# Two accumulators and one wide product in the first layer's neighbour sums

**Profiler page.** The page is one execution under the profiler, slowest core; times in us unless marked ns, Lnnn a source line. Parts: engine busy times, 40 slices in busy tenths (PEclk is TensorE's granted clock), DMA queues, the critical chain, the costliest instruction groups (busy, mean ns, idle before and its releaser), DMA issues. The chain is left out here.

```text
span 5893.4 us, 77412 instructions
## 1 busy us (share of the span) xinstructions
PE 2626.5 (45%) x19172; PEld 2083.5 (35%) x19172; DVE 3058.5 (52%) x8516; ACT 2071.0 (35%) x5988; POOL 3243.3 (55%) x3364
## 2 busy tenths in 40 slices
PE   4345344354353354343334444444444444545442
PEld 3234233233233233233222434434343443434342
DVE  8345455364364464453336555555555555555557
ACT  4233333333333333333343333333333333333333
POOL 4364554654644654654645555555555555555554
PEclk8556556566566565565557666666666666666665
DMA  3222322322322322322324333333333333333333
GB/s 95 63 73 56 80 72 52 86 54 62 84 56 63 83 60 66 82 59 65 86 48 123 101 102 103 100 105 101 103 102 100 105 101 103 100 102 104 100 105 63
DMA packets 258610, 496.15 MB, mean 84 GB/s; under 512 B 73652, under 2 KB 168364, under 8 KB 258189
## 3 DMA queue, kind: packets, MB, share of 16 engines
q0 software_dynamic: 153968, 371.50, 24.8%
q1 hardware_dynamic: 96700, 116.10, 7.4%
q10 hardware_dynamic: 7520, 3.61, 0.2%
HBM read 471.43 MB, written 59.32 MB: 90 GB/s over the span
## 5 line engine op out<-in xcount | busy, mean ns | idle before, releaser
L550 POOL DMA_INDIRECT got<-hk_table,dst x1563 | 1562.3, 1000 | 1350.0 <-PE bank L1024 724.0
L1502 POOL DMA_INDIRECT kv<-kv_table,dst_i x1611 | 1522.5, 945 | 1075.4 <-DVE wv_s L1543 624.1
L782 DVE TENSOR_TENSOR acc<-acc,bank 128x129 f32 x2187 | 634.9, 290 | 1230.3 <-remote 602.2
L1022 PE MATMUL bank<-got,oh 128*128 x2187 | 614.7, 287 | 1336.8 <-DVE acc L782 732.9
L1653 PE MATMUL bank<-q,ohT 128*128 x4833 | 565.8, 271 | 1141.5 <-issue 832.8
L1561 DVE TENSOR_TENSOR acc<-acc,bank 128x136 f32 x1611 | 467.6, 290 | 1141.5 <-remote 1083.8
L1663 PE MATMUL bank<-wv_s,oh_f 128*128 128x136 f32 x3222 | 772.9, 395 | 230.8 <-issue 226.1
L1125 ACT ACTIVATE oh<-away 128x384 bf16<-128x384 bf16 x733 | 383.1, 523 | 1331.6 <-remote 866.7
L1653 PEld LDWEIGHTS bank<-q,ohT 128*128 128x128 bf16 x4833 | 404.2, 121 | 1205.9 <-issue 1167.3
L1022 PEld LDWEIGHTS bank<-got,oh 128*128 128x128 bf16 x2187 | 282.1, 129 | 1518.9 <-issue 1184.3
L1663 PEld LDWEIGHTS bank<-wv_s,oh_f 128*128 128x128 f32 x3222 | 665.7, 285 | 374.4 <-issue 368.7
(11 more groups left out here) (216 smaller groups left out, 3259.3 us busy)
## 6 DMA issues: line engine op xcount, KB each, us to landing
lane_r<-lane_of_slot SPq DMA_DIRECT2D x269, 192.0 KB
slots_by_bin<-sorted_chunk SPq DMA_DIRECT2D x637, 61.0 KB
kv<-kv_table,dst_i POOLq DMA_INDIRECT x1611
got<-hk_table,dst POOLq DMA_INDIRECT x1563
kv_table<-qkv SPq DMA_DIRECT2D x12, 512.0 KB, 2.9
hk_table<-hk POOLq DMA_DIRECT2D x6, 772.0 KB, 5.7
own_part<-oh ACTq DMA_DIRECT2D x24, 128.0 KB, 1.8
out<-o SPq DMA_DIRECT2D x12, 256.0 KB
```

The source lines that it names most:

```text
L550: g.indirect_dma_start(out=got[:, (tile0[k] + t) % RING0, :], out_offset=None, in_=hk_d, in_offset=bass.IndirectOffsetOnAxis(dst0[:, k % 2 ...
L782: v.tensor_tensor(out=o, in0=o, in1=total0(u)[:, i * W0:(i + 1) * W0], op=ALU.add)\
L1022: t.matmul(o, w, low, start=True, stop=False)
L1502: g.indirect_dma_start(out=kv[:, r, i, :], out_offset=None, in_=kv_d, in_offset=bass.IndirectOffsetOnAxis(dst_i[:, t:t + 1], 0))\
```

**Timings so far.**

- median of 3 runs: 5880.16 us (5875.9 to 5883.26)
- the profiled execution: 5895.45 us, span 5893.4 us
- TensorE products, busy: 2626.5 us, 45% of the span
- VectorE, busy: 3058.5 us, 52%
- ScalarE, busy: 2071.0 us, 35%
- GpSimd, busy: 3243.3 us, 55%
- TensorE's granted clock: 0.622 of full speed

**Reference program.**

```python
edge_index = jnp.stack([src, dst])
h = jnp.maximum(_layernorm(x, axis=-1), 0.0)
x = x + _L0_gnn_ref(h, edge_index, L0_gnn_kernel, L0_gnn_bias)
h = jnp.maximum(_layernorm(x, axis=-1), 0.0)
x = x + _L1_gnn_ref(h, edge_index, ...)

def _L0_gnn_ref(x, edge_index, kernel, bias):     # row = src and self, col = dst and self
    msg = x[col] * ew[:, None]                    # weight 1 for an edge, 2 for a node itself
    sums = jax.ops.segment_sum(msg, row, num_segments=n)
    cnt = jax.ops.segment_sum(jnp.ones_like(ew), row, num_segments=n)
    reduced = sums / jnp.maximum(cnt, 1.0)[:, None]
    h = jnp.concatenate([reduced, x], axis=1) @ kernel + bias
    return jax.nn.relu(h)
```

**Patch.** The parts of a row are stored in the order middle, a zero, high, the one, low. One product of 258 columns (middle and zero, high and one) goes into two stretches of a bank, and a second one of 128 columns adds the low part to the first stretch. Each bin has two accumulators, acc2[:, 0] for the first stretch and acc2[:, 1] for the second, and VectorE adds both stretches in one instruction of 2 x 129 columns. As a cut now needs 258 columns, a group is two cuts with a bank for each, so the four banks hold two groups; the one-hots are made two at a time, and VectorE adds a group two turns behind. A sorting step follows every 9/4 groups of two where it followed every 3/2 groups of three. ScalarE clears the second accumulator once before the sums, and VectorE adds the two accumulators at the start of the second layer. The rest of the change finds room in SBUF: temporaries move into the second accumulator's memory, and so do two of the three parts of the second layer's queries.

```diff
@@ -50,15 +50,16 @@
 G = 3
 slot_tiles = lambda k: -(-(min((k + 1) * T * P, N_EDGES) - k * T * P) // P)
 cuts0 = lambda k: slot_tiles(k) + BINS - 1
-groups0 = lambda k: -(-cuts0(k) // G)
-members = lambda k, g: min(G, cuts0(k) - g * G)
-INC = G * groups0(0) + 2
+G0 = 2
+groups0 = lambda k: -(-cuts0(k) // G0)
+members = lambda k, g: min(G0, cuts0(k) - g * G0)
+INC = G0 * groups0(0) + 2
 RING0 = 64
-OHR = 6
+OHR = 8
 OWN = 4
 GLOT = 4
 GSEMS = 18
-LAG0 = 3
+LAG0 = 2
 ROW = 3 * D + 2
 W0 = D + 1
 PAIRS = -(-BINS // 2)
...
@@ -132,9 +133,11 @@
     rstd = sb("rstd", [P, BINS], FP32)
     nbias = sb("nbias", [P, BINS], FP32)
     k0_s = sb("k0_s", [P, 2, D], FP32)
-    wn = sb("wn", [P, 3, D], FP32)
     wT = sb("wT", [P, 3, D], FP32)
-    acc = sb("acc", [P, BINS, W], FP32)
+    acc2 = sb("acc2", [P, 2, BINS, W], FP32)
+    acc, accm = acc2[:, 1, :, :], acc2[:, 0, :, :]
+    spare = accm.rearrange("p n w -> p (n w)")
+    wn = spare[:, 0:3 * D].rearrange("p (a f) -> p a f", f=D)
 
 
     placed = ExitStack()
...
@@ -293,24 +295,29 @@
         cmp = table("cmp", [2, BINS - 1], FP32)
         cuts = table("cuts", [2], FP32)
         lohi = table("lohi", [2], FP32)
-        since = table("since", [INC], FP32)
+        since = table("since", [INC], BF16)
         pick = table("pick", [INC], BF16)
         binT = table("binT", [BLK, JS], BF16)
         negx = table("negx", [2, INC], FP32)
         slot_f = sbp(phase, "slot_f", [1, INC], I32)
         slot_row = sbp(phase, "slot_row", [1, 2, INC], I32)
         bin0_row = sbp(phase, "bin0_row", [1, 2, INC], I32)
-        away = table("away", [2, G, P], BF16)
-        oh0 = table("oh0", [OHR, G, P], BF16)
+        away = table("away", [2, G0, P], BF16)
+        oh0 = table("oh0", [OHR, G0, P], BF16)
         own_s = oh0[:, :, :, :].rearrange("p a b c -> p (a b c)").bitcast(FP32)[:, 0:OWN * 2 * D]\
             .rearrange("p (a b c) -> p a b c", a=OWN, b=2)
         s_oc = sem("s_oc")
         s_ob = sem("s_ob")
         s_ownw = [sem(f"s_ownw{i}") for i in range(OWN)]
-        hn = table("hn", [2, 2, D], FP32)
-        hT = table("hT", [2, 2, P], FP32)
-        rest = table("rest", [4, 2, D], FP32)
-        hk3 = table("hk3", [2 * LOT, ROW], BF16)
+        a = 3 * D
+        hn = spare[:, a:a + 4 * D].rearrange("p (a b f) -> p a b f", a=2, f=D)
+        a += 4 * D
+        hT = spare[:, a:a + 4 * P].rearrange("p (a b f) -> p a b f", a=2, f=P)
+        a += 4 * P
+        rest = spare[:, a:a + 8 * D].rearrange("p (a b f) -> p a b f", a=4, f=D)
+        a += 8 * D
+        hk3 = spare[:, a:a + LOT * ROW].bitcast(BF16).rearrange("p (a r) -> p a r", r=ROW)
+        HI, ONE, LOW = D + 1, 2 * D + 1, 2 * D + 2
 
         reach = oh[:, :, :, :].rearrange("p a b t -> p (a b t)").bitcast(FP32)[:, 0:TT * BINS]\
             .rearrange("p (n m) -> p n m", m=BINS)
...
@@ -391,20 +395,20 @@
 
         group0 = [sum(groups0(i) for i in range(k)) for k in range(CHUNKS + 1)]
         tile0 = [sum(slot_tiles(i) for i in range(k)) for k in range(CHUNKS + 1)]
-        added = [sum(cuts0(i) for i in range(k)) + g * G for k in range(CHUNKS) for g in range(groups0(k))]
+        added = [sum(cuts0(i) for i in range(k)) + g * G0 for k in range(CHUNKS) for g in range(groups0(k))]
         lots_of = lambda k: pieces(slot_tiles(k), GLOT)
         lot0 = [sum(len(lots_of(i)) for i in range(k)) for k in range(CHUNKS + 1)]
         lot_size = [b - a for k in range(CHUNKS) for a, b in lots_of(k)]
         arrived = lambda n: 16 * sum(lot_size[n % GSEMS:n + 1:GSEMS])
-        last_use = lambda k, t: group0[k] + min((t + BINS - 1) // G, groups0(k) - 1)
+        last_use = lambda k, t: group0[k] + min((t + BINS - 1) // G0, groups0(k) - 1)
 
         def where(tile):
             k = max(i for i in range(CHUNKS) if tile0[i] <= tile)
             return k, tile - tile0[k]
 
 
-        step_at = lambda g, n: [i for i in range(n) if 1 + 3 * i // 2 == g]
-        stage_at = lambda n, j: 1 + 3 * n // 2 + 2 * j
+        step_at = lambda g, n: [i for i in range(n) if 1 + 9 * i // 4 == g]
+        stage_at = lambda n, j: 1 + 9 * n // 4 + 3 * j
         turn_groups = lambda k: max(groups0(k - 1) if k else 0,
                                     stage_at(len(pieces(tiles_of(k), PB)), 4) if k < CHUNKS else 0)
         nodes = lambda u: range(2 * u, min(2 * u + 2, BINS))
...
@@ -414,7 +418,7 @@
         assert NEXT + step0[1] >= PAIRS + 5
 
 
-        total0 = lambda u: bank[(5, 6, 7, 3)[u % 4]]
+        total0 = lambda u, i: bank[(5, 6, 7, 3)[u % 2 * 2 + i]][:, 0:2 * W0]
 
         with nc.Block() as block:
             @block.sync
...
@@ -766,7 +769,7 @@
                 regs = {}
 
                 def add(k, g):
-                    i0 = g * G
+                    i0 = g * G0
                     u = group0[k] + g
                     if i0 % REGS == 0:
                         v.wait_ge(s_rows, k + 1)
...
@@ -778,8 +781,8 @@
                     for i in range(members(k, g)):
                         if u or i:
                             v.wait_ge(s_a0, added[u] + i)
-                        o = acc[:, bass.ds(regs[0][(i0 + i) % REGS], 1), 0:W0].rearrange("p a b -> p (a b)")
-                        v.tensor_tensor(out=o, in0=o, in1=total0(u)[:, i * W0:(i + 1) * W0], op=ALU.add)\
+                        o = acc2[:, :, bass.ds(regs[0][(i0 + i) % REGS], 1), 0:W0].rearrange("p l a b -> p (l a) b")
+                        v.tensor_tensor(out=o, in0=o, in1=total0(u, i).rearrange("p (l b) -> p l b", l=2), op=ALU.add)\
                          .then_inc(s_a0, 1)
 
                 def split_rest(u):
...
@@ -1003,25 +1006,24 @@
                             slot_row[0:1, k % 2, i0:i0 + n], engines=[mybir.EngineType.PE], min_val=0,
                             max_val=RING0 - 1, skip_runtime_bounds_check_because="masked to the ring's slots")
                     row = lambda i, a, b: got[:, bass.ds(regs[0][(i0 + i) % REGS], 1), a:b].rearrange("p a b -> p (a b)")
-                    parts = [(row(i, 2 * D, 3 * D + 1), row(i, D, 2 * D), row(i, 0, D)) for i in range(members(k, g))]
+                    parts = [(row(i, 0, LOW), row(i, LOW, LOW + D)) for i in range(members(k, g))]
                     for of_cut in parts:
                         for part in of_cut:
                             t.lower_ap(part)
                     t.wait_ge(s_oh0, u + 1)
 
-                    m = (g * G + G - 1) // GLOT
+                    m = (g * G0 + G0 - 1) // GLOT
                     if m < len(lots_of(k)):
                         n = lot0[k] + m
                         t.wait_ge(s_g[n % GSEMS], arrived(n))
-                    if u >= 4:
-                        t.wait_ge(s_a0, added[u - 3])
+                    if u >= 2:
+                        t.wait_ge(s_a0, added[u - 1])
                     for i in range(members(k, g)):
                         w = oh0[:, u % OHR, i, :]
-                        o = total0(u)[:, i * W0:(i + 1) * W0]
-                        low, mid, high = parts[i]
-                        t.matmul(o, w, low, start=True, stop=False)
-                        t.matmul(o[:, 0:D], w, mid, start=False, stop=False)
-                        ins = t.matmul(o[:, 0:D], w, high, start=False, stop=True)
+                        o = total0(u, i)
+                        mid_and_high, low = parts[i]
+                        t.matmul(o, w, mid_and_high, start=True, stop=False)
+                        ins = t.matmul(o[:, 0:D], w, low, start=False, stop=True)
                     ins.then_inc(s_m0, 1)
 
                 def pair(u):
...
@@ -1115,7 +1117,7 @@
                     if u >= 2:
                         a.wait_ge(s_oh0, u - 1)
                     for i in range(members(k, g)):
-                        n = g * G + i
+                        n = g * G0 + i
                         ins = a.activation(away[:, u % 2, i, :], iota1[:, :], ACT.Abs, scale=1.0,
                                            bias=negx[:, k % 2, n:n + 1])
                     ins.then_inc(s_away, 1)
...
@@ -1154,13 +1156,13 @@
                         if 2 * w % LOT == 0 and 2 * w >= 2 * LOT:
                             a.wait_ge(s_hkw, 16 * (2 * w // LOT - 1))
                         a.activation(acc[:, 2 * w:2 * w + m, 0:D], hk, ACT.Copy, scale=2.0)
-                        a.activation(hk3[:, 2 * w % (2 * LOT):2 * w % (2 * LOT) + m, 0:D], hk, ACT.Copy)\
+                        a.activation(hk3[:, 2 * w % (2 * LOT):2 * w % (2 * LOT) + m, HI:HI + D], hk, ACT.Copy)\
                          .then_inc(s_hi, 1)
                     if 0 <= u - 4 < PAIRS:
                         w = u - 4
                         m = len(nodes(w))
                         a.wait_ge(s_rest, w + 1)
-                        a.activation(hk3[:, 2 * w % (2 * LOT):2 * w % (2 * LOT) + m, D:2 * D],
+                        a.activation(hk3[:, 2 * w % (2 * LOT):2 * w % (2 * LOT) + m, 0:D],
```

(38 more changed lines are left out.)

**After the run.** The edit cost 3.5% of the run time.

The changed kernel takes 6088.5 us (median of 8 runs, 6074.19 to 6104.28) against 5880.73 us for the kernel before (8 runs, 5870.45 to 5895.92). The ratio is 1.0352, 95% interval 1.0336 to 1.0368: 3.5% slower, 207 us.

The account below looks back on a forecast made before the run. The prediction took the first layer's cuts, with TensorE and VectorE handing banks to each other, to set the pace. Its terms, 328 - 120 + 50 + 15 = +273 us, gave about 6150 us, range 5940 to 6400.

Parts of the forecast that it names:

- four terms: Whole kernel: wide add 328, product less -120, shallower pipeline 50, accumulators 15 us; sum +273 us.
- Its sign and its bounds: Whole kernel: slower, chance 0.83, within 5940 to 6400 us.
- the wide add: VectorE's adds of 258 columns: 0.15 us a cut more over 2187 cuts, 328 us, nearly all on the path.
- the gain of the product less: TensorE issues a third less per cut; of about 540 us of issue waits, 120 us given back.
- the shallower pipeline: Two groups of two cuts in flight instead of four of three: estimated 50 us more.
- The rate of 0.45 us a cut: VectorE where sorting steps are interleaved: three adds start 1.36 us before the next three, 0.45 us a cut.
- pauses of one engine reach the other: TensorE and VectorE in the first layer: fewer cuts in flight let pauses through, estimated 50 us.
- register loads, "which stay": TensorE's issue waits, about 540 us over 2900: much is register loads that stay, so only 120 us given back.
- Clearing and joining the accumulators: Clearing and joining accumulators: estimated 15 us more.
- The way to the other side: TensorE's issue paces the cuts, adds hide in VectorE's idle time: some 130 us faster, 5750 us; faster 0.13.

**Why the change made the kernel slower by 207 us, and where the forecast's terms missed.**

The changed kernel is 3.52% (207 us) slower than the 5881 us of before. A slowdown to about 6150 us, +273, was forecast, as the sum of four terms. Its sign and its bounds held, but three of the terms were far off: the wide add was put too high by 205 us, the gain of the product less too high by 95 us, and the shallower pipeline too low by 59 us. That the sum still came within 66 us of the measured 207 is in part luck, as these errors partly cancelled.

A chunk of edges has two stretches here: a plain one with little but sums, and one in which the sorting steps of the next chunk are interleaved with them. Their lengths are means over nine chunks of one trace of each kernel. Ratios are to the kernel before as it ran beside each, and with them us are the ratio's share of 5881.

**The main cause is two costs of about the same size, and a gain too small to pay for them.** With only the grouping changed (groups of two cuts, a bank for each, two groups in flight; three narrow products, one accumulator) the kernel took 5998.88 us, ratio 1.0186, which is 109 us more than before. Adding the second accumulator and the 258-column add on top brought 3.95%, so 2.09% or 123 us for the wide add (8 us of them spent behind the sums, in the second layer). The product less then took 0.43% or 25 us back: 109 + 123 - 25 = 207 us. By the intervals of the ratios each of the three may be off by 15 to 25 us.

**The wide add: sized at 328 us, "nearly all of it on the path".** The length of the add was forecast well: 0.42 us and 0.60 us a cut, measured 424 ns and 1.20 us for a group of two. What failed is the step from VectorE's time to the kernel's. With nothing changed in the kernel before but adds of 258 columns, VectorE worked 292 us more (634.9 to 927.1) and the kernel took 97 us more (5974.93 for 5877.94). The rate of 0.45 us a cut was read where adds follow each other with gaps of 0.21 us, and was then applied to all 2187 cuts. Of a plain stretch of 114.25 us, though, VectorE is busy for 37.05 us: it stands idle most of the time, and 11 us more work a chunk went into that idle time (114.9 us on average with narrow adds, 113.6 with wide ones). In the stretch with sorting steps, where it is busy 72.54 of 113.12 us, the width was paid for: 7.9 us a chunk (112.4 to 120.3), and again 8.8 us with four cuts in flight and three products (113.9 to 122.7). With two products the place is less clear: narrow adds of the high part alone gave back 4.4 us of the plain stretch and nothing of the other.

The page "VectorE: DVE Perf Modes" of the Trainium skill gives, in its section on the TRN2 errata, (N + 151)/0.96 ns for an fp32 add of two tensors of N columns. By that formula an estimate is 292 ns for 129 and 426 ns for 258 columns; the trace agrees, 290 and 424 ns, here with one of the two tensors in a bank of PSUM.

**The depth of the pipeline: sized at 50 us.** With pairs instead of threes and four groups still in flight the kernel took 58 us more than before (5946.92 us, ratio 1.0099), and with two groups in flight 51 us more on top. The forecast had the sign and half the size. The second step is paid in the plain stretch, which went from 116.1 to 123.7 us (114.9 before); the stretch with steps is 113.9 us after 112.4 before. In 1500 us of the sums TensorE's waits for VectorE's adds went from 368.6 us before to 660.4 with the grouping alone.

The forecast's reason was that pauses of one engine reach the other. Two kinds of pauses stand in the traces. The first are loads of addresses: both engines load those of 24 cuts at a time, from a table with one row for even and one for odd chunks. Before, such a load took 1.6 us in the even chunks, but 5.7 us on TensorE and 5.4 us on VectorE in the six odd ones. In an odd chunk, eleven of the twelve pauses of over 3 us that TensorE makes between 1380 and 1560 us stand at multiples of 12 cuts from the chunk's start. Four of those at multiples of 24 (5.0 to 5.9 us) end with its own issue, behind its load. Those 12 cuts further end with VectorE's adds: there TensorE has filled all the banks while VectorE loads its own addresses. Two of each kind, in the timeline of TensorE before (start, duration, idle before), at cuts 48, 60, 72 and 84 of the chunk:

```profile
1444.88 0.27 PE L1022 MATMUL bank<-got,oh 128*128 x1 [5.89 <-issue]
...
1459.49 0.27 PE L1022 MATMUL bank<-got,oh 128*128 x1 [5.01 <-DVE acc L782]
...
1476.61 0.27 PE L1022 MATMUL bank<-got,oh 128*128 x1 [5.01 <-issue]
...
1497.53 0.27 PE L1022 MATMUL bank<-got,oh 128*128 x1 [6.68 <-DVE acc L782]
```

These long loads are gone with groups of two: a row of the table has 172 words there and not 173, and the loads of the changed kernel take (shortest, median and longest in ns, first TensorE's):

```profile
L1005 PEldq TENSOR_LOAD <-slot_row x103: 544/1617/1807, 243.0 to 3279.2; - x103
L777 DVEq TENSOR_LOAD <-bin_row x103: 535/1602/1849, 251.6 to 3281.0; - x103
```

So the new grouping brought a gain that nobody meant, and the 109 us hold it already. Before, the sums of an odd chunk took 230.8 us from its first add to that of the next chunk and those of an even one 223.7 (means of five each, in the middle of the trace); with the grouping alone it was 237.2 and 236.1. An estimate from these is 7 us in each of six chunks, some 40 us, so that the shallower pipeline by itself costs about 150 us. That the odd length of the row makes the second row slow was read from the traces and the program, and not tried alone.

The second kind is larger. VectorE waits for a group of products though the trace has the last of them as done, and the profile puts the end of the wait to nothing on this core ("remote"). In the changed kernel TensorE's last product of a group starts at 1401.90 us and takes 0.31 us, and the add of that group starts at 1409.55 us, when ScalarE too goes on, at 1409.50:

```profile
1401.90 0.31 PE L1026 MATMUL bank<-got,oh 128*128 x1
...
1409.55 0.42 DVE L785 TENSOR_TENSOR acc<-acc,bank 128x258 f32 x1 [8.29 <-remote]
```

Such waits before adds (total, times, longest, 1300 to 2800 us), before, with the grouping alone, and in the changed kernel:

```profile
DVE acc L782 <- remote: 325.2, 46, 13.5
DVE acc L783 <- remote: 501.7, 103, 9.6
DVE acc L785 <- remote: 322.7, 58, 9.1
```

With the grouping alone they grew by 176.5 us, more than any other of VectorE's waits. What holds the hand-over there stays open, and so does how the shallower pipeline turns into lost time; that it does is what the two kernels with other groupings show (58 and 51 us).

**TensorE's product less: sized at 120 us.** It is worth 25 us (6125.83 us with the wide product split in two, ratio 1.0395, against 1.0352). The forecast took TensorE's waits that ended with its own issue, 281.0 us of 1500, and gave back a share of them; much of them was to be register loads, "which stay". In the changed kernel they are 210.9 us, but with three products and all else the same 203.9 us: they fell with the new grouping, not with the product, and the loads did not stay but fell from 5.7 to 1.6 us in the odd chunks. What a product less frees in TensorE's stream hardly shortens the kernel, since with two groups in flight TensorE can't go ahead of VectorE's adds: it waits 589.5 us for them with two products and 576.5 with three.

**Clearing and joining the accumulators: sized at 15 us.** From the last add to the end of the span it is 8 us more, and the first add starts no later (256.2 us, before 260.2). That is 7 us off, within the spread of the runs.

**The way to the other side.** It was that TensorE's issue paces the cuts and the adds hide in VectorE's idle time, for 5750 us. Half of it is true: in the plain stretch the wide adds do hide with three products. But the issue does not pace the cuts, and the shallower pipeline alone takes back more than the product gives.

What stays open besides: TensorE's granted clock in the stretches with steps (nine chunks) was 0.67 of full speed before, 0.59 in the changed kernel, 0.63 with the grouping alone and 0.64 with the wide add alone, so TensorE spends more of them at 1.2 GHz and less at 2.4. The fall alone doesn't set their length: the last two hardly differ in it, and their stretches are 113.9 and 120.3 us long. But whether the lower clock adds to the loss of the changed kernel, or only follows from longer gaps, was not separated. The price of the wide add came out as 101 us at twelve cuts in flight, 123 at four with three products, and 82 with two (ratio 1.0213 with narrow adds of the first stretch, 1.0352 with wide ones); by the intervals these three don't differ for certain.

**What to carry to other kernels.**

A change that trades instructions on one engine for columns on another often needs more room in PSUM, and that room is pipeline depth: price the groups in flight as a term of its own. Here smaller groups and fewer of them cost 109 us where the traded product gave 25. Both engines of such a hand-over stop now and then (VectorE for up to 13.5 us before), and the fewer cuts are in flight, the sooner the other stops too. A change of grouping can also move a table that nobody thought of: look in the traces of both kernels at how long the loads of addresses take, as here the 5.4 to 5.7 us of every second chunk became 1.6. And before a longer instruction is multiplied by its count, cut the stage into its stretches and look how busy the engine is in each: with three products, about a third of 292 us of added work was paid, nearly all of it in the stretch where that engine was busiest.

**What the runs showed of the hardware that was not expected.**

**One product of 258 columns for two of 129** saves a weight load and an instruction but hardly any time of the engine. In a plain stretch at the same granted clock of 0.50, TensorE's products are busy 35.20 us in 183 instructions with the wide product and 35.14 us in 265 with three products, while its weight loads fall from 25.12 to 18.09 us. Over the whole kernel it is 2727.0 against 2743.7 us, with 16985 and 19172 products.

**A load of 24 addresses** into registers by one instruction took 1.6 us or 5.4 to 5.7 us (5.67 on TensorE, 5.37 on VectorE), and which it was went by the row of the table: the first row always 1.6 us, the second one the long time where it begins 173 words behind the first, and 1.6 us where it begins 172 words behind. Both kernels with groups of three have the long loads, all six with groups of two have none. A row's start was not moved by itself.

**VectorE's address step** between two adds took 57 ns in seven of these eight kernels and 69 ns in the one whose narrow adds took the second stretch to its accumulator, which lies at an offset. There the idle times before adds are 0.15 and 0.22 us in turn:

```profile
L785 DVEq FUSED_REGOPS  x2187: 69/69/69, 245.9 to 3216.8; - x199
```
